# A four-block transformer step on eight cores: bias row, V bias, group sums, GpSimd rounding, minima, and layer norms by token chunk

## The diff under test

- Bias row: kqb is loaded as one row into a tile that VectorE blanks first, where 128 equal rows were loaded.
- V bias: its matmul stands after the variance matmuls of the group norm, where it stood just before the q, k, v projections.
- Group sums: the sum over tokens comes out of the instruction that makes x1, and the second moment out of one that multiplies (x1 - mean) by x1; bn_stats, gdev and its matmul go. gamma of the norm is put on x1c.
- GpSimd rounding: tensor_scalar in place of an addition of zeros; the scaling of wf2 waits for the first layer norm.
- Minima: the single-head attention computes its scores a second time, keys on the partitions, and a matmul adds the negated minimum, so that Exp's result is used without transposes and copies.
- Layer norms: moments, deviations and scaling chunk by chunk, from tok directly (no centred tile). In the last one the sums take xf, where they took centred and scaled pairing weights (psum_s).
- Experts: the last two, chunk by chunk; the second half of the output folds waits for an addition, in the other bank; fewer dummy matmuls in several places.

```diff
 # TensorE, group norm
-            keep_clock(5, GN_BANK)
-            pe.wait_ge(gdev_ready, 1)
-            pe.wait_ge(mean_done, 1)
-            pe.matmul(PS[:, GN_BANK, 0:1], gdev[:, :], mv[:, GN, 0, 0:1], start=True, stop=True).then_inc(gdev_mean_ready, 1)
-            pe.matmul(PS[:, GMEAN_BANK, 0:1], gmat, mv[:, GN, 0, 0:1], start=True, stop=True).then_inc(gmean_ready, 1)
-            keep_clock(1, V_BANK)
+            keep_clock(4, GN_BANK)
+            pe.wait_ge(x1_done, 1)
+            pe.matmul(PS[:, GMEAN_BANK, 0:1], gmat, gtot[:, :], start=True, stop=True).then_inc(gmean_ready, 1)
+            keep_clock(3, W0T_BANK)
             pe.wait_ge(gnu_done, 1)
 ...
-            keep_clock(6, V_BANK)
+            pe.wait_ge(loaded["row"], 16)
+            pe.matmul(PS[:, V_BANK, 0:NCH * C], ones[0:1, :], row[:, R_BV1:R_BV1 + C].unsqueeze(1).to_broadcast([1, NCH, C]),
+                      start=True, stop=False)
+            keep_clock(5, W0T_BANK)
 # TensorE, single-head attention
-            for c in range(NCH):
-                pe.matmul(PS[:, S2_BANK[c], 0:T], q2[:, P * c:P * c + P], x2[:, :], start=True, stop=True).then_inc(s2_ready, 1)
-            keep_clock(3, PT2_BANK[0])
-            for c in range(NCH):
-                pe.wait_ge(exp2_done, c + 1)
-                for k in range(NCH):
-                    i = pe.transpose(PS[:, PT2_BANK[c], P * k:P * k + P], p2[:, c, P * k:P * k + P], ident)
-                i.then_inc(pt2_ready, 1)
+            def keys(c):
+                for k in range(NCH):
+                    pe.matmul(PS[:, ST2_BANK[c], P * k:P * k + P], x2[:, P * k:P * k + P], q2[:, P * c:P * c + P], start=(k == 0), stop=False)
+            def over_max(c):
+                pe.wait_ge(max2_done, c + 1)
+                pe.matmul(PS[:, ST2_BANK[c], 0:T], mx2[:, c:c + 1].to_broadcast([P, P]),
+                          ident_r[:, :].unsqueeze(1).to_broadcast([P, NCH, P]), start=False, stop=True).then_inc(st2_ready, 1)
+            queries(0)
+            keys(0)
+            queries(1)
+            over_max(0)
+            keys(1)
+            over_max(1)
+            keep_clock(1, Q2_BANK)
 # TensorE, last experts
+            for c in range(NCH):
+                for e in range(E - 2, E):
+                    expert_out(e, (c,))
 ...
+            pe.wait_ge(moe_added, NCH * (E - 2) + 3)
             for h in range(4, HEADS):
                 i = fold_out(h, PS[:, M_BANK[1], C * (h - 4):C * (h - 4) + C])
             i.then_inc(m_ready, 1)
-            keep_clock(3, CTX3_BANK[0])
 # TensorE, last layer norm
-                pe.wait_ge(psum_done, c + 1)
-                pe.matmul(PS[:, XSUM_BANK[c], 0:P // 2], centred[:, c, :], psum_s[:, c, :], start=True, stop=True).then_inc(xsum_ready, 1)
+                pe.wait_ge(norm_done[3], c + 1)
+                pe.matmul(PS[:, XSUM_BANK[c], 0:P // 2], xf[:, c, :], in_s[:, S_PSUM2:S_PSUM2 + P // 2], start=True, stop=True).then_inc(xsum_ready, 1)
 # ScalarE
-            act.dma_start(kqb[:, :], d["kqb"]).then_inc(loaded["kqb"], 16)
+            act.wait_ge(kqb_blank, 1)
+            act.dma_start(kqb[0:1, :], d["kqb"]).then_inc(loaded["kqb"], 16)
+            def first_root(k):
+                for c in range(NCH):
+                    act.wait_ge(var_done[k - 1], c + 1)
+                    st.link(act.activation(lnv[:, k, c:c + 1], mv[:, k, c, 1:2], ACT.Ln, bias=eps_ln[:, :]))
+                    act.activation(y0[:, k, c:c + 1], lnv[:, k, c:c + 1], ACT.Exp, scale=-0.5).then_inc(y0_done[k - 1], 1)
 # VectorE, group norm
-            st.link(dve.bn_stats(stat[:, GN, 0, :], x1[:, :]))
-            dve.bn_aggr(mv[:, GN, 0, :], stat[:, GN, 0, :]).then_inc(mean_done, 1)
 ...
+            gmean = PS[:, GMEAN_BANK, 0:1]
+            dve.scalar_tensor_tensor(x1c[:, :], x1[:, :], gmean, x1[:, :], ALU.subtract, ALU.mult, accum_out=gnu[:, :]).then_inc(gnu_done, 1)
 # VectorE, layer norms
+            def moments(k, c, src):
+                dve.bn_stats(stat[:, k, c, :], src).then_inc(stat_done, 1)
+                variance(k, c)
+            def variance(k, c):
+                dve.wait_ge(stat_done, NCH * (k - 1) + c + 1)
+                dve.bn_aggr(mv[:, k, c, :], stat[:, k, c, :]).then_inc(var_done[k - 1], 1)
+                dve.wait_ge(var_done[k - 1], c + 1)
+                dve.tensor_scalar(t1[:, k, c:c + 1], mv[:, k, c, 1:2], LN_EPS, -0.5, ALU.add, ALU.mult).then_inc(half_done, 1)
+            def deviations(k, chunks):
+                for c in chunks:
+                    y = y0[:, k, c:c + 1]
+                    dve.wait_ge(half_done, NCH * (k - 1) + c + 1)
+                    dve.wait_ge(y0_done[k - 1], c + 1)
+                    dve.scalar_tensor_tensor(t2[:, k, c:c + 1], y, y, t1[:, k, c:c + 1], ALU.mult, ALU.mult).then_inc(newton_done, 1)
 ...
+            def normalise(k, c, src, dst, f0):
+                dve.wait_ge(root_done, NCH * (k - 1) + c + 1)
+                dve.tensor_scalar(dst[:, c, f0:C], src[:, f0:C], mv[:, k, c, 0:1], rstd[:, k, c:c + 1], ALU.subtract,
+                                  ALU.mult).then_inc(norm_done[k - 1], 1)
 # VectorE, second layer norm; the fourth likewise
+            for c in range(NCH):
+                deviations(LNE, (c,))
+                normalise(LNE, c, tokens(c), xe, 0)
 # VectorE, the last two experts and the third layer norm
+            for c in range(NCH):
+                for n in range(2):
+                    dve.wait_ge(eo_ready, E - 1 + 2 * c + n)
+                    add_expert(E - 2 + n, c)
+                    dve.wait_ge(moe_added, NCH * (E - 2) + 2 * c + n + 1)
+                moments(LN3, c, tokens(c))
+            for c in range(NCH):
+                deviations(LN3, (c,))
+                normalise(LN3, c, tokens(c), xs[:, 1, :, :], 1)
 # GpSimd
-                st.link(pool.tensor_tensor(w1_hi[:, e, :], w1[:, e, :], zeros[:, :], ALU.add))
+                st.link(pool.tensor_scalar(w1_hi[:, e, :], w1[:, e, :], 1.0, 0.0, ALU.mult, ALU.add))
 ...
+            pool.wait_ge(norm_done[0], NCH)
             pool.wait_ge(loaded["wf2"], 16)
```

More of the change, by code:

```diff
@@ L142, in build @@
         a8, x2, q2 = sb("a8", [P, C]), sb("x2", [P, T]), sb("q2", [P, T])
-        mn2 = sb("mn2", [P, NCH])
-        p2, pt2 = sb("p2", [P, NCH, T]), sb("pt2", [P, NCH, T])
+        mx2 = sb("mx2", [P, NCH], F32R)
+        p2 = sb("p2", [P, NCH, NCH, P])
         xm2 = sb("xm2", [P, NCH, C + 1])
@@ L200, in build @@
         norm_done = [sem(f"norm_done{k}") for k in range(4)]
-        stat_done, root_done, psum_done = sems("stat_done root_done psum_done")
+        stat_done, half_done, newton_done, root_done = sems("stat_done half_done newton_done root_done")
         xt_ready, xhi_done, xlo_done = sems("xt_ready xhi_done xlo_done")
         a8_ready, a8_done, a_ready, ahi_done, alo_done = sems("a8_ready a8_done a_ready ahi_done alo_done")
-        x2_done, q2_ready, q2_done, s2_ready, min2_done, exp2_done, pt2_ready = sems(
-            "x2_done q2_ready q2_done s2_ready min2_done exp2_done pt2_ready")
+        x2_done, q2_ready, q2_done, s2_ready, max2_done, st2_ready, exp2_done = sems(
+            "x2_done q2_ready q2_done s2_ready max2_done st2_ready exp2_done")
         xm2_ready, xm2_done, out2_ready, out2_added = sems("xm2_ready xm2_done out2_ready out2_added")
-        pt2_copied = [sem(f"pt2_copied{c}") for c in range(NCH)]
         route_ready, rl_done, rexp_done, comb_done, combt_ready, combt_done, b2_ready = sems(
@@ L229, in eo_place @@
         def eo_place(e, c):
-            if e == E - 1 and c == 1:
+            if e >= E - 2 and c == 1:
                 return H_BANK[e % len(H_BANK)], 0
@@ L503, in residual @@
                 pe.matmul(PS[:, TOK_BANK[c], 0:C], x1b[:, P * c:P * c + P], ident, start=True, stop=False)
-            pe.wait_ge(loaded["row"], 16)
-            pe.matmul(PS[:, V_BANK, 0:NCH * C], ones[0:1, :], row[:, R_BV1:R_BV1 + C].unsqueeze(1).to_broadcast([1, NCH, C]),
-                      start=True, stop=False)
             pe.wait_ge(loaded["wqkv1"], 16)
@@ L604, in _, with queries @@
             pe.wait_ge(q2_done, 1)
-            for c in range(NCH):
+            pe.wait_ge(tok_copied, 2)
+            def queries(c):
                 pe.matmul(PS[:, S2_BANK[c], 0:T], q2[:, P * c:P * c + P], x2[:, :], start=True, stop=True).then_inc(s2_ready, 1)
-            pe.wait_ge(tok_copied, 2)
-            keep_clock(3, PT2_BANK[0])
+            def keys(c):
[12 more added lines that the diff above has]
+            keep_clock(1, Q2_BANK)
+            pe.wait_ge(xm2_done, 1)
             for c in range(NCH):
@@ L612, in _ @@
                 for k in range(NCH):
-                    i = pe.transpose(PS[:, PT2_BANK[c], P * k:P * k + P], p2[:, c, P * k:P * k + P], ident)
-                i.then_inc(pt2_ready, 1)
-            pe.wait_ge(xm2_done, 1)
-            for c in range(NCH):
-                pe.wait_ge(pt2_copied[c], 1)
-                for k in range(NCH):
```

(113 more changed lines are left out.)

56 lines of the change are left out of this document (21 added, 35 removed).

## What the kernel has to compute

```python
x = L0(x)   # linear attention, 16 features: softplus(Q), softplus(K), V gated by max + mean of x; x + gamma * out
x = L1(x)   # group norm over 32 groups of 4 channels, 8-head attention of 16 channels a head, projection; x + out
t = tokens(x)                                   # 256 tokens x 128
t = t + softmax(q @ k.T) @ v                    # L2 attention, one head of 128, on layer_norm(t)
t = t + moe(layer_norm(t))                      # 8 experts, hidden 256, gelu, the top 2 by softmax
t = t + attention(layer_norm(t))                # L3 attention, 8 heads of 128, output projection
t = t + haar_ffn(layer_norm(t))                 # low band of a 2-D Haar transform, 128 -> 512 -> 64, gelu, inverse
```

## The kernel as it stood

| | before |
|---|---|
| median of the timed runs | 98.72 us |
| the profiled execution's own time | 98.94 us |
| its span on the slowest core | 96.9 us (the cores: 95.5 to 96.9) |
| granted TensorE clock | 1.0 on seven cores, 0.996 on one |
| busy: PE, VectorE, ScalarE, GpSimd | 93%, 59%, 48%, 27% |
| chain that ended last: PE, VectorE, DMA | 82%, 9%, 3% (kqb) |
| keep_clock matmuls (L376) | 15.4 us of PE's 90.0 us busy |

### Its profile

How to read it: one execution, slowest core, us unless ns; L and a number is a source line. 1 busy time by engine, 2 the same in 40 slices (tenths; PEclk the granted TensorE clock), 3 DMA queues, 4 the chain that set the end, 5 groups by cost and what they waited for, 6 DMA issues and landing times.

```text
span 96.9 us, 1862 instructions; the slowest of 8 cores (95.5 to 96.9 us)
## 1 busy us (share of the span) xinstructions
PE 90.0 (93%) x665; PEld 77.5 (80%) x665; DVE 57.5 (59%) x195; ACT 46.6 (48%) x109; POOL 26.4 (27%) x52
## 2 busy tenths in 40 slices
PE   6699999989999985999999999999999999999980
PEld 3465888877654974868999998999999999898870
DVE  3303355359632395869375436765879798789830
ACT  0531101564454233624295558447787866750640
POOL 7570001999999993000000000023000000000000
PEclk9999999999999999999999999999999999999998
DMA  2989999970000000000000000000000000000001
GB/s 58 234 231 285 322 299 351 333 283 17 0 0 0 0 7 3 0 0 0 0 0 10 0 0 0 0 0 0 7 0 0 0 0 0 10 0 0 0 0 54
DMA packets 2234, 6.07 MB, mean 63 GB/s; under 512 B 401, under 2 KB 1202, under 8 KB 1970
## 3 DMA queue, kind: packets, MB, share of 16 engines
q1 hardware_dynamic: 1904, 5.77, 19.2%
q10 hardware_dynamic: 322, 0.19, 0.7%
HBM read 5.83 MB, written 0.13 MB: 61 GB/s over the span
## 4 chain that ended last, share of the span: by engine, by line
PE 82%; DVE 9%; DMA 3%; issue 2%; ACT 1%; DVEq 0%; ACTq 0%
PE PS L376 9%; PE PS L658 8%; PE PS L491 4%; PE PS L740 4%; PE PS L731 4%; PE PS L752 4%; DMA kqb<-dram_kqb 3%; PE PS L481 3%; PE PS L431 2%; PE PS L642 2%; PE PS L743 2%; PE PS L440 2%; PE PS L647 2%; PE PS L643 2%; PE PS L717 2%; PE PS L718 2%
## 5 line engine op out<-in xcount | busy, mean ns | idle before, releaser
L376 PE MATMUL PS<-zeros 128*128 128x128 f32 x104 | 15.4, 291 | 0.0
L376 PEld LDWEIGHTS PS<-zeros 128*128 128x128 f32 x104 | 13.9, 203 | 1.4 <-issue 1.3
L658 PE MATMUL PS<-w,hT 128*128 128x128 f32 x64 | 8.4, 278 | 0.0
L366 POOL TENSOR_TENSOR xs_hi<-xs,zeros 128x256 fp32r<-128x256 f32 x1 | 0.7, 726 | 27.5 <-DVE xs L1123 27.5
L658 PEld LDWEIGHTS PS<-w,hT 128*128 128x128 f32 x64 | 7.7, 191 | 0.5 <-issue 0.5
L1210 DVE SCALAR_TENSOR_TENSOR tok<-PS,comb,tok 128x128 f32<-128x128 f32 x16 | 4.9, 346 | 5.3 <-PE PS L658 5.3
L933 ACT ACTIVATE hT<-PS,in_b 128x256 f32<-128x256 f32 x16 | 6.6, 470 | 3.0 <-PE PS L658 2.9
L959 ACT ACTIVATE p<-PS,mn 128x256 f32<-128x256 f32 x16 | 6.7, 475 | 1.1 <-DVE mn L1231 0.6
L340 POOL TENSOR_TENSOR wfold<-wraw 128x1143 f32<-128x1143 f32 x3 | 6.3, 2086 | 0.0
L872 ACT ACTIVATE p<-PS 128x1024 f32<-128x1024 f32 x4 | 4.1, 1024 | 4.2 <-PE PS L481 4.2
L359 POOL TENSOR_TENSOR w_lo<-w,w_hi 128x256 fp32r<-128x256 f32 x8 | 5.9, 736 | 0.6
(11 more groups left out here) (265 smaller groups left out, 219.6 us busy)
## 6 DMA issues: line engine op xcount, KB each, us to landing
w<-dram_w SPq DMA_DIRECT2D x2, 1024.0 KB, 14.8
wraw<-dram_wv SPq DMA_DIRECT2D x1, 576.0 KB, 7.6
woT<-dram_wo SPq DMA_DIRECT2D x1, 576.0 KB, 9.0
wraw<-dram_wq SPq DMA_DIRECT2D x1, 576.0 KB, 9.8
wraw<-dram_wk SPq DMA_DIRECT2D x1, 576.0 KB, 11.6
wf1raw<-dram_wf SPq DMA_DIRECT2D x1, 256.0 KB, 15.0
wf<-dram_wf SPq DMA_DIRECT2D x1, 256.0 KB, 15.0
in_a<-dram_a SPq DMA_DIRECT2D x1, 208.0 KB, 3.1
```

The lines of the kernel that those rows point to most:

```text
L376: pe.matmul(PS[:, bank, 0:P], zeros[:, 0:P], zeros[:, 0:P], start=True, stop=True)
L658: i = pe.matmul(PS[:, bank, at:at + C], hT[:, e % 2, hc, P * c:P * c + P], w2[:, e, hc, :], start=(hc == 0), stop=(hc == HC - 1))
```

## Measured

The kernel now needs 2.6% more time.

| | before | after |
|---|---|---|
| median of the timed runs | 98.83 us | 101.59 us |
| the profiled execution's own time | 98.94 us | 101.72 us |
| its span, slowest core | 96.9 us | 99.7 us |
| spans of the eight cores | 95.5 to 96.9 us | 95.4 to 99.7 us |
| granted clock by core | 0.996 to 1.0 | 0.965 to 1.0 |

The kernel became slower: ratio 1.0255, with a 95% interval of 1.0219 to 1.0291. The forecast was 96.7 us.

What follows compares the result with a forecast made beforehand. With TensorE running or refilling the clock nearly throughout, dependent chains between stages were taken to set the time. Terms 0.8 + 0.8 + 1.0 + 0.6 - 0.5 - 0.1 - 0.6 gave 2.0 us less: 96.7 us, between 95.8 and 97.7 us.

Steps and rivals of the forecast that it cites:

- The row's load is issued some 0.3 us later; there is room for that: Start of the kernel: kqb's one-row load goes out about 0.3 us later, behind a 0.17 us VectorE blank, without harm.
- kqb itself, 0.8 us gained: Start: one-row kqb lands first and its two small matmul groups move ahead of in_a, about 0.8 us gained.
- Group norm and V bias, 0.8 us together: Group norm: second-moment pass 0.35 us, one small step before xn gone 0.2 us, V bias issued earlier 0.25 us.
- First layer norm, up to 1.4 us back from GpSimd, 0.4 us of it lost to the chunks: First layer norm: GpSimd's split ends earlier and wf2 scaling waits; up to 1.4 us back, chunks cost 0.4, net 1.0 us.
- Single-head attention, 0.6 us: Weight transposes and copies go; a reversed score, a matmul with the maximum and a longer wait replace them; net 0.6 us gained.
- Norms by chunk, 0.5, 0.1 and 0.6 us lost in the second, third and last: Layer norms: serial chunk steps lose 0.5 us in the second, 0.1 in the third; last norm's sums await xf, losing 0.6.
- The strongest way to slower: Serial chunk steps cost 1 us in each of four norms, later in_b cancels early kqb: near 99.5 us; slower 0.04.

## Afterwards

### Why the prediction was wrong

The forecast was 96.7 us, 2.0 us less; measured were 101.59 us, 2.8 us more. The main cause is the bias row. It was meant to shorten the first load, that of the biases kqb, and it delayed another one, in_b (the tile with the identity, the group matrix and the biases), that three engines wait for. The bias row alone, put on the kernel before, made it 2.2% slower (100.68 against 98.46 us), and with the row undone the full change had the ratio 1.0087 (99.21 us) in place of 1.0255. A fall of TensorE's clock behind the second norm cost another 0.6 us, and the layer norms by chunk took away all that the other repairs brought. The account of the slowest cores agrees: core 7 of before had 96.9 us, core 5 of after 99.7 us. Of those 2.8 us, 1.5 us passed before the first use of in_b on TensorE (9.20 against 7.69 us) and 1.4 us in the stage of the experts (20.45 against 19.02 us), where the clock had fallen to its half level. The rest of the core's program together took 0.2 us less than before.

Step by step:

- **"The row's load is issued some 0.3 us later; there is room for that": this step failed.** VectorE's blank took 0.09 us, not 0.17 us, and kqb went out 0.19 us later; what counts is in_b behind it, issued 0.26 to 0.30 us later. The prediction looked at one core, where in_b was first used at 5.49 us by GpSimd and needed at 7.69 us by TensorE. But its landing already varied from 3.4 to 5.4 us behind its issue over the cores. Issued later and behind a one-row load, it took 3.6 to 7.7 us. In its place the runs show a load that hangs on its place among the others: SyncE issues the first 576 KB weight at 1.64 us, in_b went out at 1.18 us before and at 1.44 us after. Issued at 0.74 us with the one-row kqb kept, in_b was there by 5.2 us on all cores. Between 2 and 10 us the transfers of core 5 kept the DMA engines at a share of 0.84 to 1.02 (159 to 297 GB/s); on core 7 of before the share was 0.79 to 1.04. The packets in the trace show how in_b is drawn out. It has 128 of 1272 bytes. On core 5, 63 of them start behind the first packet of a 576 KB weight, and 175 packets of such weights start before the last of in_b does, at 7.77 us. On core 7 of before it was 35 and 20, the last at 4.69 us. Why in_b falls behind on some cores only (on core 3 of the same execution it was 51 and 20) stays open, and so does how much of the delay is due to the later issue and how much to the 128 small packets of kqb that are no longer ahead of it; no run has one without the other. The Trainium skill, in DMA: Bandwidth & Descriptors, section "Issuing engines are not separate DMA queues", says that DMAs started by different engines "will ultimately run on the same 16 DMA engines and interleave with each other". The mixed packets of in_b, issued by ScalarE, and of the weights, issued by SyncE, agree with that.
- **kqb itself, 0.8 us gained:** right on two of eight cores only. There the first use of in_b moved from 7.29-7.76 us to 6.63 and 6.91 us. On three more kqb was early too (first used at 3.05 to 3.22 us, against 3.74 to 4.21 us before), but in_b then landed after 8 us. On the last three kqb itself was first used at 3.77 to 3.98 us, hardly earlier than before. The time is set by the slowest core, so the two early ones count for nothing.
- **The clock was left out: the second failure.** TensorE waited 0.65 us and then 0.38 us for the two chunks of the second norm, with fewer dummy matmuls. On cores 3 and 5 the granted clock then fell (2 us stretches at 0.54 to 0.61), and the stage of the experts took 1.3 us more than on the cores that kept the clock (20.46 and 20.45 against 19.17 us). With dummy matmuls in those gaps no core of the traced execution fell, and with the row also undone the kernel took 98.88 us, where it took 99.21 us with the row undone alone. By the ratios (1.0022 and 1.0087, each against the kernel before on the same chip) the fall cost 0.6 us. Behind the wait for in_b it fell as well, on cores 2, 4 and 5 (down to 0.50); what that fall cost is not told apart from the wait. The Trainium skill, in TensorE: Matmul & The Clock Gate, section "What's actually happening", describes a block that sets the clock "based on how busy the PE has been recently". Both falls behind idle stretches agree.
- **Group norm and V bias, 0.8 us together:** about right. From the first use of in_b to the projection behind the 8-head attention it was 0.85 us in the kernel with the row undone and the clock kept (25.30 to 24.45 us), 0.50 us in the full change (24.80 us). The two were not tried apart.
- **First layer norm, up to 1.4 us back from GpSimd, 0.4 us of it lost to the chunks:** the mechanism was right. With the norms as before, the stage from that projection to the norm's transposes lost 1.40 us (4.16 to 2.76 us), so the contention was sized right: two steps of VectorE that took 1.02 and 1.25 us beside GpSimd took 0.47 and 0.48 us without it. The chunks cost 0.63 us where 0.4 us was put down, since ScalarE's Ln and Exp run once for each chunk and the second Newton step waits for the second Exp. The Trainium skill, in SBUF — State Buffer, section "SBUF: two separate sides", calls the port pair shared by VectorE and GpSimd an exclusive lock, which a VectorE instruction in a two-port mode or with two inputs in SBUF contends for (the latter only against a GpSimd instruction that reads SBUF). The longer steps beside GpSimd agree.
- **Single-head attention, 0.6 us:** mis-sized. It brought 0.15 us (4.57 to 4.42 us). The transposes and copies went, but each chunk's minimum, its matmul and its Exp stand in a chain, and the reversed scores of the first chunk run ahead of the second chunk's scores.
- **Norms by chunk, 0.5, 0.1 and 0.6 us lost in the second, third and last:** right in mechanism and too small: 0.75, 0.15 and 0.75 us. The third has the experts' new order, the later output folds and fewer dummy matmuls in it. With the first norm's 0.63 us they cost 2.3 us, where the forecast had 1.6 us, and as much as the four repairs bring (2.4 us, from 88.82 to 86.40 us from the first use of in_b to the end). That is why the kernel with the row undone and the clock kept up stands where it stood before (98.88 against 98.66 us, ratio 1.0022 with 0.9992 to 1.0051).
- **The strongest way to slower** named both in_b's later issue and serial chunk steps, at 99.5 us; its own terms (1 us in each of four norms in place of 1.6 us in all, and kqb's 0.8 us gone) add up to 99.9 us. Both happened, though the chunk steps at 2.3 us and not 4 us. It was given too little weight (0.04), and the delay of in_b too low a price: it did not only take back what the early kqb gave, and the falls of the clock behind the waits were not in it.

With kqb's 0.8 us struck out, 0.7 us more for the steps by chunk and 0.45 us less for the single-head attention, the forecast's 2.0 us less comes down to nothing (0.05 us), which is about what the kernel with the row undone and the clock kept up measured (0.2 us more than before). The late in_b and the fall of the clock are the rest.

That the norms by chunk were a loss and the four repairs a gain is shown from the other side as well: the V bias, group sums, GpSimd roundings and minima alone, on the kernel before, took 96.39 us, ratio 0.9769 (0.9746 to 0.9793). That this is near the forecast of 96.7 us is chance: it is another kernel, without the row and without the norms by chunk.

### What to carry to other kernels

Look at the landing times of a load on every core before moving its issue, even by a quarter of a microsecond, and ask which large transfers its packets will now mix with. Putting the load that engines wait for first is not free either: with in_b ahead of kqb, in_b was early and kqb and in_a late, and the kernel took 100.07 us, still slower than before. Splitting a chain of small dependent steps by chunk lost time in all four norms here (0.15 to 0.75 us each): the inputs of the two chunks came close together, and steps of the two chunks side by side hide each other's latency. That it pays where the second chunk's input comes later than the first chunk's chain takes is a guess that no run here tested. After each change that opens idle time on TensorE, look at the granted clock of every core behind it.

### What the runs showed of the hardware that was not expected

- The landing of one 159 KB load went from at most 5.4 us to at most 7.7 us when it was issued 0.26 to 0.30 us later and behind a load of one row in place of 128, beside transfers that kept the DMA engines as busy before as after, and it differed between cores of one execution by 4.1 us.
- The clock fell behind the second norm on two cores of eight in the profile of the full change, on three with the row undone and on five with in_b issued first, with the same instructions on every core; why it fell on those and not on the others is not settled by these runs. A fall cost a core 1.3 us on a stage of 19.2 us.
- VectorE's two 128x1 Newton steps took 1.25 us beside GpSimd's work and 0.48 us when GpSimd was silent.
